# Reciprocals in both layouts, states inside the kernel generation, weight sums ahead of the reload: a change to a fused state-space and linear-layer kernel

**Profile.** How to read it: one execution, slowest core, us unless ns; L and a number is a source line. 1 busy time by engine, 2 the same in 40 slices (tenths; PEclk the granted TensorE clock), 3 DMA queues, 4 the chain that set the end, 5 groups by cost and what they waited for, 6 DMA issues and landing times.

```text
span 1996.4 us, 25870 instructions; the slowest of 8 cores (1979.3 to 1996.4 us)
## 1 busy us (share of the span) xinstructions
PE 1853.1 (93%) x8846; PEld 859.6 (43%) x8846; DVE 1100.0 (55%) x1414; ACT 430.7 (22%) x638; POOL 153.0 (8%) x293
## 2 busy tenths in 40 slices
PE   5788999999996999999998999999995999999983
PEld 3743344444442444444433344444442444444452
DVE  4225444444436665666655566666656665666642
ACT  2114222222110111111124322222110111111122
POOL 2000000000000011000010000000000000000000
PEclk9998999999998999999999999999997999999985
DMA  9503566666666678777695688888887677777659
GB/s 178 91 2 106 119 106 102 104 105 103 100 123 159 127 146 149 127 128 127 128 176 159 132 173 166 176 168 165 166 179 176 121 127 127 128 129 128 109 181 296
DMA packets 107613, 275.14 MB, mean 138 GB/s; under 512 B 10071, under 2 KB 46425, under 8 KB 107353
## 3 DMA queue, kind: packets, MB, share of 16 engines
q0 software_dynamic: 41616, 151.34, 50.9%
q1 hardware_dynamic: 65870, 122.16, 18.8%
HBM read 347.98 MB, written 76.81 MB: 213 GB/s over the span
## 4 chain that ended last, share of the span: by engine, by line
PE 86%; DMA 8%; DVE 2%; issue 2%; ACT 1%; SPq 0%; DVEq 0%; ACTq 0%; POOLq 0%
PE ps L517 82%; DMA W<-V 2%; DMA OUT<-W 2%; DMA G<-TS 1%; DMA S<-ZD 1%; DMA TS<-S 1%; PE ps L479 1%; PE ps L439 0%; PE ps L486 0%; PE ps L480 0%; PE ps L489 0%; PE ps L478 0%; PE ps L440 0%; DVE W L1302 0%; DMA G<-cst 0%
## 5 line engine op out<-in xcount | busy, mean ns | idle before, releaser
L517 PE MATMUL ps<-G,W 128*128 128x512 bf16 x7168 | 1563.0, 380 | 42.7 <-DVE W L1010 32.7
L517 PEld LDWEIGHTS ps<-G,W 128*128 128x128 bf16 x7168 | 699.8, 98 | 896.7 <-issue 66.1
L988 DVE TENSOR_TENSOR W<-W 128x2048 bf16<-128x2048 bf16 x64 | 78.4, 1224 | 306.9 <-DMA W<-V 176.6
L271 POOL DMA_DIRECT2D W<-V x128 | 67.8, 538 | 969.1 <-PE ps L517 932.6
L271 POOL DMA_DIRECT2D W<-U x128 | 67.6, 528 | 768.0 <-PE ps L517 706.3
L1362 ACT ACTIVATE S<-S 128x1024 f32<-128x1024 bf16 x56 | 59.3, 1059 | 307.9 <-DVE S L1248 278.0
L1032 DVE TENSOR_TENSOR S<-S 128x512 f32<-128x512 f32 x124 | 85.1, 686 | 36.5 <-ACT S L1395 36.4
L1395 ACT ACTIVATE S<-G 128x512 f32<-128x512 bf16 x128 | 80.2, 626 | 89.2 <-DVE S L1032 89.2
L1010 DVE TENSOR_TENSOR W<-W 128x2048 bf16<-128x2048 bf16 x64 | 78.1, 1220 | 25.4 <-DMA W<-V 21.9
L1239 DVE TENSOR_TENSOR snap<-snap,S 128x512 f32<-128x512 f32 x32 | 22.2, 693 | 125.2 <-DMA S<-YD 124.4
L998 DVE TENSOR_TENSOR W<-W 128x2048 bf16<-128x2048 bf16 x64 | 78.4, 1226 | 6.7
(11 more groups left out here) (285 smaller groups left out, 1170.9 us busy)
## 6 DMA issues: line engine op xcount, KB each, us to landing
W<-V POOLq DMA_DIRECT2D x128, 512.0 KB, 7.1
W<-U POOLq DMA_DIRECT2D x128, 512.0 KB, 7.9
G<-u POOLq DMA_DIRECT2D x32, 512.0 KB, 28.5
YD<-G SPq DMA_DIRECT2D x64, 256.0 KB, 2.8
S<-YD SPq DMA_DIRECT2D x32, 512.0 KB, 10.4
OUT<-S SPq DMA_DIRECT2D x64, 256.0 KB, 5.8
OUT<-W SPq DMA_DIRECT2D x32, 512.0 KB, 12.2
ZD<-S SPq DMA_DIRECT2D x28, 512.0 KB, 6.9
```

The costliest lines, as they stand in the source:

```text
L271: g.dma_start(out=W[:, o:o + 2048], in_=src[r, :, x:x + 2048]).then_inc(sA[name][n % 2], 16)
L517: return t.matmul(o, w, x, start=start, stop=stop, skip_group_check=True)
L988: v.tensor_tensor(wt_(n, "S3"), wt_(n, "A11"), wt_(n, "S1"), OP.subtract).then_inc(dW["S3"], 1)
```

**Starting point.**

- median of the runs: 1996.44 us (1994.44 to 2120.13)
- profiled execution: 1998.09 us, its span 1996.4 us
- TensorE (PE) busy: 1853.1 us, 93%
- VectorE (DVE) busy: 1100.0 us, 55%
- ScalarE (ACT) busy: 430.7 us, 22%
- GpSimd (POOL) busy: 153.0 us, 8%
- PE busy in 80 to 100 us: 14.10 us
- PE busy in 120 to 140 us: 16.31 us
- PE busy in 605 to 625 us (first seam): 5.45 us
- DMA moved: 275.14 MB, 138 GB/s

**Reference program.**

```python
def _s4_kernel(Lambda, p, q, B, Ct, step, L):
    Omega = jnp.exp(-2j * jnp.pi * (jnp.arange(L) / L))
    g = 2.0 / step * ((1.0 - Omega) / (1.0 + Omega))
    c = 2.0 / (1.0 + Omega)
    denom = g[:, None] - Lambda[None, :]
    cauchy = lambda v: (v[None, :] / denom).sum(-1)
    k00, k01 = cauchy(Ct.conj() * B), cauchy(Ct.conj() * p)
    k10, k11 = cauchy(q.conj() * B), cauchy(q.conj() * p)
    at_roots = c * (k00 - k01 * (1.0 / (1.0 + k11)) * k10)
    return jnp.fft.ifft(at_roots, L).real
# x: (8, 2048, 4096)
K = _s4_kernel(Lambda, p, q, B, Ct, step, 4096)
y = irfft(rfft(u, n=8192) * rfft(K, n=8192), n=8192)[..., :4096] + D[0] * u
x = layernorm(x + y)
W_eff = (U_top * relu(S_top * alpha + beta)) @ Vh_top + (U_tail * S_tail) @ Vh_tail
        + (U_tail_r * S_tail_r * relu(D)) @ R @ Vh_tail_r
x = layernorm(x + x @ W_eff.T + bias)
```

**Modification.**

- The denominators' reciprocals are evaluated twice, once with the state index on the partitions (R, DR) and once with the roots on them (RT, DT), where before RT and DT were transposed on TensorE from R and DR, and copied by ScalarE. GpSimd, which only issued transfers, does the multiplications and additions of this, and TensorE spreads two rows of constants over the partitions; the sums (k_sum) stand between the squarings. The weighted sums of RT and DT now take both as the moving operand, with a small transpose behind them.
- The first four products of the stage, over float32 rows of 5 in two halves, are made over 10 rows at once (4 matmuls in place of 8), and the small matmul that VectorE waits for stands after the second of them.
- States 0 to 8 of the first pass are computed inside the kernel generation, and all copies of the first pass's states are ScalarE's; states lie in S rather than in G.
- At the seams the four weight sums of the next round stand ahead of the differences T1, which wait for the reload; the third block is reloaded on GpSimd's queue; P1 goes ahead of P3, and P2 goes last in the first round of a pass.
- The last sums of the second layer norm are made by 4 wide matmuls, a copy and 4 small ones in place of 16 narrow ones.

```diff
-    DT = scratch(2048)
+    RD = scratch(4096)
+    RDv = RD.rearrange("p (j w s) -> p j w s", w=2, s=128)
+    RT, DT = RDv[:, :, 0, :], RDv[:, :, 1, :]
     Pst = [scratch(128) for _ in range(8)]
...
+    QL = scratch(128)
+    dg = scratch(256)
+    rows, ee = tanb[:, 0:256], tanb[:, 256:512]
     kv = scratch(128)
     krow = scratch(128)
     zrow = scratch(128)
...
+        if p == 0 and c == 15:
+            return zlast[:, 512 * tb:512 * tb + 512]
+        if p == 0:
+            return S[:, 1024 * (c - 1) + 512 * tb:1024 * (c - 1) + 512 * tb + 512]
         return pc(ROLE[p]["T3" if c < 8 else "T4"], 2 * (c % 8) + tb)
 
...
+    def gpsimd_kernel_gen(g):
+        tant = C("wt").rearrange("p (j h c) -> p j h c", h=2, c=4)
+
+        def halves(h):
+            hs = slice(64 * h, 64 * h + 64)
+            g.tensor_tensor(DT[:, :, hs], tant[:, :, h, 1].unsqueeze(2).broadcast_to([128, 16, 64]),
+                            rows[:, hs].unsqueeze(1).broadcast_to([128, 16, 64]), OP.add).then_inc(kPL, 1)
+
+        def dr(b):
+            sl = slice(512 * b, 512 * b + 512)
+            g.wait_ge(kDV, DV_K[f"R{b}"])
+            g.tensor_tensor(dbuf[:, sl], dbuf[:, sl], rbuf[:, sl], OP.mult).then_inc(kPL, 1)
+        g.wait_ge(kAC, AC_K["rows"])
+        halves(0)
+        halves(1)
+        dr(0)
+        g.wait_ge(kPL, PL_K["Dp1"])
+        g.tensor_tensor(RT, DT, DT, OP.mult).then_inc(kPL, 1)
+        dr(1)
+        g.wait_ge(kPL, PL_K["sq"])
+        g.tensor_tensor(RT, RT, rows[:, 128:256].unsqueeze(1).broadcast_to([128, 16, 128]), OP.add
+                        ).then_inc(kPL, 1)
+        dr(2)
+        dr(3)
+        for b in range(4):
+            sl = slice(4 * b, 4 * b + 4)
+            g.wait_ge(kDV, DV_K[f"RT{b}"])
+            g.tensor_tensor(DT[:, sl, :], DT[:, sl, :], RT[:, sl, :], OP.mult).then_inc(kPL, 1)
 
...
+        gpsimd_kernel_gen(g)
         for n in range(64):
...
-            if n < 63 and i == 0:
+            if n % 32 == 0:
+                g.wait_ge(dW["S2"], n + 1)
+                g.wait_ge(pP, pd(n, "P1"))
+                load_w(n + 1, "A11")
+                g.wait_ge(dW["S4"], n + 1)
+                g.wait_ge(pP, pd(n, "P6"))
+                load_w(n + 1, "A22")
+                g.wait_ge(pP, pd(n, "P2"))
+                load_w(n + 1, "A12")
+            elif i == 0:
...
+            if n % 32 == 15:
+                g.wait_ge(sTs[0], 16 * 8 * (n // 32 + 1))
+                g.wait_ge(sTs[1], 16 * 7 * (n // 32 + 1))
+                g.wait_ge(pP, pd(n, "P5"))
+                for k in range(3):
+                    g.dma_start(out=pcs(ROLE[n // 32]["T1"], 5 * k, 5 * k + 5),
+                                in_=TS[2, :, 2560 * k:2560 * k + 2560]).then_inc(sT[2][k], 16)
...
         s.dma_start(out=cst, in_=IN["cst"][:, :]).then_inc(sCst, 16)
+        s.dma_start(out=uq, in_=IN["uq"][:, :]).then_inc(sUq, 16)
         for h in range(2):
             s.dma_start(out=tanb[64 * h:64 * h + 64, :],
                         in_=bass.AP(IN["tan"], h * 2048, [[0, 64], [1, 2048]])).then_inc(sTan, 16)
-        s.dma_start(out=uq[0:5, :], in_=IN["uq"][:, :]).then_inc(sUq, 16)
...
                     s.wait_ge(pP, pd(n, "P6"))
                     reload_t(R["T2"], 0, 0)
                     reload_t(R["T2"], 0, 1)
-                    s.wait_ge(pP, pd(n, "P1"))
-                    reload_t(R["B11"], 1, 0)
-                    reload_t(R["B11"], 1, 1)
                     s.wait_ge(sTs[0], 16 * 8 * (p + 1))
                     s.wait_ge(sTs[1], 16 * 7 * (p + 1))
                     reload_t(R["T2"], 0, 2)
-                    reload_t(R["B11"], 1, 2)
-                    s.wait_ge(pP, pd(n, "P5"))
+                    s.wait_ge(pP, pd(n, "P1"))
                     for k in range(3):
-                        reload_t(R["T1"], 2, k)
+                        reload_t(R["B11"], 1, k)
...
+    def k_sum(t, j):
+        sl = slice(j * 128, j * 128 + 128)
+        o = bank(3)[:, 8 * j:8 * j + 8]
+        if j % 4 == 0:
+            t.wait_ge(kPL, PL_K[f"DR{j // 4}"])
+        t.matmul(o, rbuf[:, sl], col[:, 40:48], start=True, stop=False)
+        return t.matmul(o, dbuf[:, sl], col[:, 48:56], start=False, stop=True)
+
+    def state_in(t, c, tb):
+        R = ROLE[0]
+        b = R[f"B{c // 8 + 1}{tb + 1}"]
+        t.wait_ge(sU[8 * (c // 8) + 4 * tb + (c % 8) // 2], 16)
+        o = bank((c % 2) * 2 + tb)
+        t.matmul(o, HRb[:, 0:128], pc(b, 2 * c % 16), start=True, stop=False, skip_group_check=True)
+        m = t.matmul(o, HRb[:, 128:256], pc(b, (2 * c + 1) % 16), start=False, stop=c == 0,
+                     skip_group_check=True)
+        if c == 0:
+            m.then_inc(pZ, 1)
+
+    def state_step(t, c, tb):
+        t.wait_ge(aZ, 2 * c - 1 + tb)
+        t.matmul(bank((c % 2) * 2 + tb), MTb[:, :], zc(0, c, tb), start=False, stop=True,
+                 skip_group_check=True).then_inc(pZ, 1)
+
+    def state(t, c):
+        for tb in range(2):
+            state_in(t, c, tb)
+        for tb in range(2):
+            state_step(t, c, tb)
...
         t.wait_ge(kDV, DV_K["ql"])
         t.wait_ge(sUq, 16)
         for j in range(4):
-            t.matmul(bank(4 + j), QL[0:5, 0:128], uq[0:5, j * 512:j * 512 + 512], start=True, stop=False)
-            t.matmul(bank(4 + j), QL[0:5, 128:256], uq[0:5, 2048 + j * 512:2048 + j * 512 + 512],
-                     start=False, stop=True).then_inc(pQ, 1)
-        t.wait_ge(kDV, DV_K["epid"])
-        t.matmul(bank(0)[:, 504:506], C("ON")[0:64, :], col[0:64, 60:62], start=True, stop=True
-                 ).then_inc(kPE, 1)
+            if j == 2:
+                t.wait_ge(kDV, DV_K["epid"])
+                t.matmul(bank(0)[:, 504:506], C("ON")[0:64, :], col[0:64, 60:62], start=True, stop=True
+                         ).then_inc(kPE, 1)
+            t.matmul(bank(4 + j), QL[0:10, :], uq[:, j * 512:j * 512 + 512], start=True, stop=True
+                     ).then_inc(pQ, 1)
...
                 t.matmul(b[:, 0:128], PTst[s % 2], Pst[s], start=True, stop=True)
             t.matmul(b[:, 128:256], Pst[s], PTst[s % 2], start=True, stop=True)
             t.matmul(b[:, 256:256 + k], PTst[s % 2], H[:, 0:k], start=True, stop=True).then_inc(kPE, 1)
+            if s == 1:
+                t.wait_ge(kDV, DV_K["dgL"])
+                t.matmul(bank(2)[:, 0:256], C("ON"), dg, start=True, stop=True).then_inc(kPE, 1)
+            if 3 <= s < 7:
+                k_sum(t, s - 3)
+        for j in range(4, 7):
+            k_sum(t, j)
         t.wait_ge(kAC, AC_K["H7"])
         t.matmul(bank(1)[:, 0:128], H[:, 0:128], C("I"), start=True, stop=True)
         t.matmul(bank(1)[:, 128:256], H[:, 128:256], C("I"), start=True, stop=True).then_inc(kPE, 1)
+        k_sum(t, 7)
...
-        rhs12 = col[:, 40:56]
-        for b in range(4):
-            t.wait_ge(kDV, DV_K[f"DR{b}"])
-            if b:
-                t.wait_ge(kAC, AC_K[f"DT{b - 1}"])
-            for i in range(4):
-                j = 4 * b + i
-                sl = slice(j * 128, j * 128 + 128)
-                t.matmul(bank(1)[:, 384 + 8 * j:392 + 8 * j], rbuf[:, sl], rhs12[:, 0:8], start=True, stop=False)
-                t.matmul(bank(1)[:, 384 + 8 * j:392 + 8 * j], dbuf[:, sl], rhs12[:, 8:16], start=False, stop=True)
-                t.matmul(bank(2)[:, 128 * i:128 * i + 128], rbuf[:, sl], C("I"), start=True, stop=True)
-                m = t.matmul(bank(3)[:, 128 * i:128 * i + 128], dbuf[:, sl], C("I"), start=True, stop=True)
-            m.then_inc(kPE, 1)
-        t.wait_ge(kAC, AC_K["DT3"])
+        for j in range(8, 16):
+            m = k_sum(t, j)
+        m.then_inc(kPE, 1)
+        t.wait_ge(kAC, AC_K["HC"])
+        for tb in range(2):
+            state_in(t, 0, tb)
+        t.wait_ge(kAC, AC_K["rows"])
+        t.wait_ge(kDV, DV_K["kvs"])
+        state(t, 1)
+        state(t, 2)
+        t.wait_ge(kPL, PL_K["DT3"])
         t.wait_ge(kDV, DV_K["wt3"])
         t.wait_ge(dQ, 4)
         for j in range(16):
-            t.matmul(bank(5)[:, 0:8], RT[:, j * 128:j * 128 + 128], C("wt")[:, 8 * j:8 * j + 8],
-                     start=(j == 0), stop=(j == 15))
-        for j in range(16):
-            m = t.matmul(bank(5)[:, 8:16], DT[:, j * 128:j * 128 + 128], C("wt")[:, 8 * j:8 * j + 8],
-                         start=(j == 0), stop=(j == 15))
+            m = t.matmul(bank(5)[0:8, 0:256], C("wt")[:, 8 * j:8 * j + 8], RD[:, 256 * j:256 * j + 256],
+                         start=j == 0, stop=j == 15)
         m.then_inc(kPE, 1)
+        for tb in range(2):
+            state_in(t, 3, tb)
+        t.wait_ge(kDV, DV_K["eeR"])
+        t.matmul(bank(4)[:, 256:264], ee[0:8, 0:128], C("I")[0:8, 0:8], start=True, stop=True)
+        t.matmul(bank(4)[:, 264:272], ee[0:8, 128:256], C("I")[0:8, 0:8], start=True, stop=True
+                 ).then_inc(kPE, 1)
+        for tb in range(2):
+            state_step(t, 3, tb)
+        for tb in range(2):
+            state_in(t, 4, tb)
```

(256 more changed lines are left out.)

103 lines of the change are left out of this document (49 added, 54 removed), and 6 rows, old and new, of the table DV_K.

**After the run.** New time over old: 0.9619, so faster.

The changed kernel took 1920.64 us in the median (1918.95 to 1994.34), against 1996.62 us: a ratio of 0.9619, 95% interval 0.9603 to 0.9635. In some executions of any of these kernels the cores of one die run some per cent longer at a lower granted clock; such a run sets the upper end here, ratios leave such runs out, and two of the four runs of the last experiment were of that kind. The profiled execution took 1919.04 us, its slowest core 1917.1 us.

The account below looks back on a forecast made before the run. TensorE was taken to bound the kernel, except in the kernel generation's short dependent steps and at the seams, where it waits. The terms 24 + 10 + 10 + 3 = 47 us gave about 1949 us, range 1929 to 1970.

Parts of the forecast that it names:

- 34 us for this part: Kernel generation and first pass's states: weighted sums 24 us earlier, plus net 10 us from the states.
- States: Nine of fifteen move into the generation's gaps, lengthening it by about 6 us; net gain 10 us.
- Begin of the weighted sums: In the generation: they begin at about 70 us in place of 94.45, 24 us earlier.
- The first 10 us: Start of the generation: halved float32 products and the passing small matmul cut 21.6 us to about 11.
- the sum of 24 us: Generation up to the weighted sums: 24 us earlier, the 10 us at its start included.
- GpSimd's speed: Second set of reciprocals: weighted sums begin at about 62 us at VectorE's 0.70 us a unit, 81 at three times that.
- The strongest rival: GpSimd needs six times VectorE's time, seams give nothing: about 2003 us; slower by over 2% given 0.03.
- Seams: Both seams: about 5 us gained at each, 10 together, as P6 still needs the reload and six differences.
- the wait for the fourth weight sum: At both seams: TensorE's 32.7 us of waiting for this sum leaves.
- Tail: End of the kernel: a gain of 2 to 4 us, entered as 3 in the sum.

Follow-up runs that it names:

- the last experiment: Changed kernel with the three differences T1 of the second seam alone put back ahead of the normalising step: 1913.77 and 1918.43 us, ratio 0.9603.

**Why the prediction was wrong.**

The direction was right and the size too small: 47 us forecast, 76 measured (0.9619 of the kernel before, 0.9603 to 0.9635), below the range of 1929 to 1970 us.

**The main cause** is the kernel generation with the first pass's states. With these alone changed, and the seams, first rounds and last sums as before, the kernel took 1937.8 us, 59.7 under the kernel before, and the convolution's outputs began at 113.0 in place of 165.7 us. The prediction had 34 us for this part; it was 53. Of the 19 us between them some 6 lie in what the states were thought to cost, 6.5 in the weighted sums, 3.5 in the mean and about 3 in a rest that no run takes apart; one more step missed by 9 us and was made good by chance. The terms:

- *States.* The prediction let nine of fifteen states move into the generation and had them lengthen it by about 6 us, a net of 10 (it counted 54 matmuls; there are 52). The lengthening is the step that failed. With the nine states taken out again and made behind the generation, the kernel took 1935.5 us, 14.8 more, and the generation ended no earlier: its last step on VectorE starts at 94.2 us without them and at 93.4 with them (126.0 in the kernel before). The generation is a chain of short steps between engines, with some 4 us of VectorE's small steps on the first sums in one place and a copy of VectorE's between any two products of its last chain, and TensorE's extra work fell in these gaps.
- *Weighted sums.* The prediction left their length at 13.8 us. As 16 products with an 8-column weight and 256 moving columns, in place of 32 with a 128-column weight and 8 moving columns, they took 7.25 us. The change says so, and the prediction passed it over: 6.5 us.
- *The mean.* Not in the sum at all. ScalarE now makes all copies of the first pass's states, so VectorE has made the four weight sums of round 0 long before the mean is ready; in the kernel before they stood ahead of its copy. With those sums held back the outputs began 3.5 us later and the kernel took 1925.1 us, 4.5 more (the interval of this total reaches the changed kernel's). *The rest:* from the end of the generation to the outputs the time fell from 39.7 to 19.4 us, and the states and the mean leave some 3 us of this. TensorE's slower pace in the kernel before is a likely part, argued and not shown: there four matmuls of 512 columns took 1.87 us right behind the generation and 1.03 us five us later, and the float32 product ahead of the mean's subtraction took 2.04 us where it takes 1.02 in the kernel after.
- *Begin of the weighted sums.* Here the number was right for a wrong reason. The prediction had them 24 us earlier, 10 by halving the first float32 products and letting a small matmul pass them, 14 by the reciprocals in place of transposes. They came 24.9 us earlier. The first 10 us failed: the prediction had the way from the first product to the squarings shrink from 21.6 to 11 us, and it took 20.2. With as many first products as before, and the small matmul behind them, the squarings began only 1.1 us later and the kernel was no slower (1918.5 us), since TensorE waits 6.05 us for ScalarE in any case: ScalarE now has twelve operations on the roots, and they wait until 17.1 us for the roots' transfer. The squarings did begin 8.1 us earlier (28.6 in place of 36.7), 7.0 of them for another reason: the first products start at 8.4 in place of 15.1 us, because the small transfer that they wait for is issued ahead of the roots' table. In the kernel before their other operand was ready at 11.9 us, so the transfer was what they waited for; that its place in the queue gives the 7.0 us is read from the traces, as no run put it back. And with the transposes back in place of the second reciprocals, the kernel took 1923.2 us, 2.6 more, and the outputs began 5.3 us later. The rest, some 10 us (24.9 less 8.1, less the 7.2 by which the weighted sums began later with the transposes back), lies in the sums of the first reciprocals, four of sixteen of which stand in waits between the squarings, and in the small steps on them, which no longer stand behind transposes. No run took this apart. So the sum of 24 us came out by luck.

GpSimd's speed, named as the least sure term, was well placed: 1.26 us a unit against VectorE's 0.70, VectorE waiting 5.6 us for it. The strongest rival, GpSimd six times as slow and a time of 2003 us, did not come about.

**Seams.** The prediction counted 5 us at each. The first gave 5.7. The second lost 3.8 (56.7 us before, 60.5 after). The step that failed is that the wait for the fourth weight sum would leave: in the second pass this sum stands behind a normalising step for whose transfer VectorE waited 23.2 us (it is issued behind those of the reload), and there TensorE still waited 18.9 us for the sum, of 21.3 before. At the first seam, where no such step stands, the wait fell from 11.4 to 3.9 us. The differences T1, which the kernel before made inside this wait, were moved behind it. With T1 of the second seam alone put back ahead of the normalising step the seam took 56.0 us, so the moved differences carry the loss.

**Left out of the sum.** The V rounds of each pass became 6.1 and 5.1 us shorter, for which the prediction had no term. In the kernel before, the first round of a pass had waits for ScalarE, 2.27 us long in the first pass, and the granted clock of the ten us that hold it was 0.83; in the kernel after, PE is busy without a gap there, at 1.00. Putting order and loads back was worth 3.0 and 4.3 us of this. The rest, 3.1 and 0.8 us, came with the generation alone changed: in the kernel before the granted clock was 0.50 in 165 to 170 us and 0.84 in the next five, and in the kernel after 0.73 and 0.93 in the ten us from 112 on; that this is the cause is not shown. **Tail.** The prediction had 2 to 4 us here. Ahead of the statistics the profiles show 5.4 us, and with the last sums as before (and seams and first rounds too) this stretch took 6 us more again. The writing of the output behind them took 6.3 us less, and this can't be put down to the change: it took 59.0 us before and 52.7 after, but 52.6 with the old last sums and 57.7 with only the weight sums of round 0 held back, and from 52.8 to 61.9 us by core in the one profiled execution of the kernel before.

**What to carry to other kernels.**

Where a stage is a chain of short dependent steps, independent work of the next stage put between them can be free: 52 matmuls of 512 columns cost nothing inside the generation, and 14.8 us behind it. Ask of an operation that is taken out what else ran beneath it or could: 16.5 us of transposes were worth 2.6 us in the whole. When work is moved past a wait, look at which other pass has a different wait in that place; the same reordering gained 5.7 us at one seam and lost 3.8 at the other. And where the first work of a kernel waits for a small transfer, see what is issued ahead of it: the first products started 6.8 us earlier with theirs ahead of the roots' table.

**What the runs showed of the hardware.**

- Float32 products with few weight columns and many moving ones were the cheaper form: 0.45 us each for 8 weight columns and 256 moving ones (7.25 us for 16), where the two that each stands in for, of 128 weight columns and 8 moving ones, took 0.43 us each (13.8 us for 32). The weight load took 333 ns a record for 128 columns, and 91 ns for 8.
- GpSimd took 1.26 us for a 128x512 float32 multiplication of two inputs that takes VectorE 0.70 us, and 4.55 us for an addition over 128x2048. VectorE's reciprocal of 128x512 float32 took 3.31 to 3.36 us.
- The first float32 products of 512 columns took 1.71 us each in the kernel before, with a granted clock of 1.00 in the rows for 15 to 20 and 20 to 29 us. The later one of 512 columns, ahead of the mean's subtraction, took 2.04 us where the granted clock fell (0.64 in 160 to 165 us) and 1.02 us in the kernel after at 1.00. The first ones ran as slowly as at the lower level (the very first record pair took 2.04 us too), and the row of the clock didn't show it. Nor did it right behind the generation: four matmuls of 512 columns took 1.87 us at 126 us and 1.03 us at 131 us, with 1.00 in both rows.
